# LoRA rows gathered in one indirect DMA, bias carried by a spare LoRA row, a second bank for the second layer-1 product, last batches reordered and the last store split

**Profile.** The page is one execution under the profiler, slowest core; times in us unless marked ns, Lnnn a source line. Parts: engine busy times, 40 slices in busy tenths (PEclk is TensorE's granted clock), DMA queues, the critical chain, the costliest instruction groups (busy, mean ns, idle before and its releaser), DMA issues.

```text
span 104.7 us, 1681 instructions
## 1 busy us (share of the span) xinstructions
PE 96.1 (92%) x564; PEld 79.9 (76%) x564; DVE 62.3 (59%) x195; ACT 34.9 (33%) x70; POOL 13.4 (13%) x18
## 2 busy tenths in 40 slices
PE   3999999999649999996999999999999999999950
PEld 1468999994215659566988998998998998999940
DVE  1100062742395037999799689978968964456860
ACT  0040341012080292672078058148238303221010
POOL 0480035000058036300000000000000000000000
PEclk9999999999995999999999999999999999999995
DMA  2999999999985069004994391020011002020004
GB/s 46 378 247 272 304 386 419 425 407 416 329 346 241 0 206 394 6 3 135 415 383 175 56 391 59 0 82 18 0 52 48 6 19 81 3 100 0 0 27 174
DMA packets 4606, 18.46 MB, mean 176 GB/s; under 512 B 628, under 2 KB 628, under 8 KB 3574
## 3 DMA queue, kind: packets, MB, share of 16 engines
q1 hardware_dynamic: 3284, 15.94, 41.6%
q10 hardware_dynamic: 1250, 2.29, 6.1%
q0 software_dynamic: 64, 0.13, 0.9%
HBM read 16.26 MB, written 2.10 MB: 175 GB/s over the span
## 4 chain that ended last, share of the span: by engine, by line
PE 83%; DVE 8%; issue 4%; ACT 1%; DVEq 0%
PE bank L714 8%; PE bank L778 7%; PE bank L780 7%; PE bank L779 7%; PE bank L664 6%; PE bank L636 5%; PE bank L730 4%; PE bank L725 4%; PE bank L772 3%; PE bank L646 3%; PE bank L785 3%; DVE xT L554 2%; PE bank L760 2%; PE bank L732 2%; PE bank L727 2%
## 5 line engine op out<-in xcount | busy, mean ns | idle before, releaser
L778 PE MATMUL bank<-mix1h,yTh 128*128 128x256 f32 (+1 forms) x52 | 16.2, 311 | 0.0
L780 PE MATMUL bank<-mix1h,yTl 128*128 128x256 f32 (+1 forms) x52 | 16.1, 309 | 0.0
L779 PE MATMUL bank<-mix1l,yTh 128*128 128x256 f32 (+1 forms) x52 | 16.0, 307 | 0.0
L714 PE MATMUL bank<-cond1f,xT 128*128 128x512 f32 x24 | 12.7, 656 | 2.4 <-issue 2.4
L532 DVE TENSOR_TENSOR cond1l<-cond1f,cond1h 128x1024 fp32r<-128x1024 f32 x10 | 12.2, 1222 | 1.1 <-ACT cond1h L342 0.8
L342 ACT CAST cond1h<-cond1f 128x1024 fp32r<-128x1024 f32 x10 | 10.5, 1048 | 0.0
L778 PEld LDWEIGHTS bank<-mix1h,yTh 128*128 128x128 f32 x52 | 9.8, 189 | 0.0
L779 PEld LDWEIGHTS bank<-mix1l,yTh 128*128 128x128 f32 x52 | 9.8, 189 | 0.0
L780 PEld LDWEIGHTS bank<-mix1h,yTl 128*128 128x128 f32 x52 | 9.8, 188 | 0.0
L714 PEld LDWEIGHTS bank<-cond1f,xT 128*128 128x128 f32 x24 | 4.5, 208 | 6.5 <-issue 6.5
L382 ACT ACTIVATE ex<-low 128x8 f32<-128x8 f32 x8 | 1.7, 209 | 23.3 <-DVE low L481 23.3
(11 more groups left out here) (110 smaller groups left out, 187.5 us busy)
## 6 DMA issues: line engine op xcount, KB each, us to landing
cond1f<-cond_dram SPq DMA_DIRECT2D x8, 1024.0 KB, 5.8
xT<-xT_dram SPq DMA_DIRECT2D x4, 512.0 KB, 6.6
xn<-xn_dram SPq DMA_DIRECT2D x4, 512.0 KB, 6.1
out_dram<-out_sb ACTq DMA_DIRECT2D x8, 256.0 KB, 2.0
mix1f<-mix_dram SPq DMA_DIRECT2D x1, 784.0 KB, 12.6
head<-head_dram SPq DMA_DIRECT2D x1, 768.0 KB, 5.8
mix1f<-mix_dram SPq DMA_DIRECT2D x1, 512.0 KB, 13.4
head<-head_dram SPq DMA_DIRECT2D x1, 502.0 KB, 3.8
```

What stands on the lines that cost most here:

```text
L714: last = mm(y_ps[:], xT[:, b, k], cond1f[b][:, k], start=k == 0, stop=k == K - 1)
L778: mm(ps, yTh[b % 2][:, k], h[:, k], start=k == 0, stop=False, skip_group_check=True)
L779: mm(ps, yTh[b % 2][:, k], l[:, k], start=False, stop=False, skip_group_check=True)
L780: return mm(ps, yTl[b % 2][:, k], h[:, k], start=False, stop=k == K - 1, skip_group_check=True)
```

**Old kernel.**

| what | value |
|---|---|
| measured time, median of 3 runs | 105.94 us (104.57 to 106.24) |
| time of the profiled execution | 106.41 us |
| its span, first to last instruction | 104.7 us |
| mean granted TensorE clock | 0.974 |
| TensorE matmuls busy | 96.1 us (92%), 564 instructions |
| VectorE busy | 62.3 us (59%), 195 instructions |
| ScalarE busy | 34.9 us (33%) |
| GpSimd busy | 13.4 us (13%) |
| chain that ended last | TensorE 83%, VectorE 8%, issue 4%, ScalarE 1% |
| lora loads, issue to landing | 4.7 to 5.1 us, eight DMAs issued from 3.0 to 5.3 us |
| last DVE addition begins, last PE matmul ends | 101.47 us, about 101.5 us |

**Task.**

```python
def block0(x, slot, W, b, As, Bs, A0, B0, Wr):
    c = einsum('bti,oi->bto', x, W) + b
    h = einsum('bti,bir->btr', x, As[slot])              # R = 16, slot: 8 indices into 32
    c = c + 2.0 * einsum('btr,bro->bto', h, Bs[slot])
    logits = c @ Wr.T                                    # 4 experts
    gates = softmax over the top 2 logits, else 0
    mid = einsum('tf,erf->ter', c, A0)
    return x + sum_e gates * einsum('ter,eor->teo', mid, B0) * 4.0

def block1(x, slot, V, Wb, bb, Wg, A1, B1):
    y = einsum('bsi,boi->bso', x, V[slot])               # a whole 512 x 512 matrix per batch
    route_w = top 2 of softmax(y @ Wg.T), renormalised   # 8 experts
    h = einsum('bnd,erd->bner', y, A1)
    return x + y @ Wb.T + bb + einsum of (h * route_w) with B1
```

**Patch.** The eight LoRA loads become one indirect DMA on GpSimd over 128 partitions, with row indices computed on VectorE from a small table. Head is loaded in three pieces instead of two, the first x load is issued behind it, and the up0 load (now one DMA of a doubled array) is issued after all x. WARM falls from 3 to 2. The bias is no longer seeded by matmuls: its folded row is copied onto a spare row of own_lora, which meets a column of ones in h0. Batch 1's y gets bank 2. q0_batch(7) is done in one piece and the h0 transposition and q0_lora of the second unit come earlier. GpSimd's mix subtraction waits until hw0 of the second unit is written. At the end the transposition of y of the last batch and the mix products of the last two batches are reordered, and the last batch is finished and stored in two halves, one from SyncE and one from ScalarE.

```diff
     CB = D - OA
     NP = NB // 2
     NR = NB - 2
-    WARM = 3
+    WARM = 2
     LORA_SCALE = 2.0
     FFN0_SCALE = 4.0
 
...
         low1 = head[:, C_LOW1:C_MINE]
         mine = head[:, C_MINE:C_BASE]
         base0 = head[:, C_BASE:C_BASE + K * D].rearrange("p (k d) -> p k d", k=K)
-        slots = sb("slots", [1, 2 * NB], i32)
+        sidx = sb("sidx", [P, 2], i32)
+        idx = sb("idx", [P, 1], i32)
+        slots = sb("slots", [1, NB], i32)
         lora = sb("lora", [NB * R, 2 * D])
         loraBT = sb("loraBT", [P, K, P])
         warm = sb("warm", [P, D])
         yTf = warm[:].rearrange("p (k t) -> p k t", k=K)
-        biasx = loraBT
-        biasq = sb("biasq", [T, Q0])
+
+        BROW = (2 * R, 0)
+        biasx = sb("biasx", [P, K, BROW[0] + 1])
         own_lora = sb("own_lora", [P, NB, Q0])
 
         left = sb("left", [P, K, NP, R + Q0 + R])
...
         loraAT_ps = bank[0]
         loraBT_ps = bank[1]
         loraq_ps = bank[2][:, 0:Q0]
-        biasq_ps = bank[3][:, 0:Q0]
+        biasq_ps = bank[3][0:BROW[0] + 1, 0:Q0]
         fold_ps = [bank[i][:, 0:2 * Q0].rearrange("p (k q) -> p k q", k=2) for i in (4, 7)]
         W0 = 2 * (R + Q0)
         q0_ps = [bank[i][:, 0:(b1 - b0) // 2 * W0].rearrange("p (j w) -> p j w", w=W0)
...
         hw0T_ps = [bank[3], bank[4], bank[7]]
         HWU = [(0, 2), (2, 6), (6, NB)]
         delta0_ps = [[bank[2], bank[3]], [bank[3], bank[7]], [bank[3], bank[7]], [bank[3], bank[3]]]
-        y_ps = bank[0]
+        y_ps = [bank[2] if b == 1 else bank[0] for b in range(NB)]
         yT_ps = bank[1]
         hw1T_ps = bank[2]
         outA_ps = [bank[5][:, 0:CA], bank[6][:, 0:CA]]
         outB_ps = [bank[4][:, 0:CB], bank[7][:, 0:CB]]
 
+        sidx_in = sem("sidx_in")
         slots_in = sem("slots_in")
-        head_in = [sem(f"head_in{c}") for c in range(2)]
+        idx_ready = sem("idx_ready")
+        lora_in = sem("lora_in")
+        HEAD = [(0, C_BASE + D), (C_BASE + D, C_BASE + 3 * D), (C_BASE + 3 * D, C_BASE + 4 * D)]
+        head_in = [sem(f"head_in{c}") for c in range(len(HEAD))]
         x_in = [sem(f"x_in{j}") for j in range(NP)]
         xn_in = [sem(f"xn_in{j}") for j in range(NP)]
         up0_in = sem("up0_in")
...
         hw1T_lo = sem("hw1T_lo")
         out_done = sem("out_done")
         out_ready = sem("out_ready")
+        stored_last = [sem(f"stored_last{c}") for c in range(2)]
         stored = [sem(f"stored{s}") for s in range(2)]
-
-        lora_of = {"sp": range(0, 3), "act": range(3, 6), "pool": range(6, 8)}
-        lora_in = {who: sem(f"lora_in_{who}") for who in lora_of}
-
-        def load_lora(eng, who):
-            for b in lora_of[who]:
-                s = eng.value_load(slots[0:1, b:b + 1], min_val=0, max_val=lora_dram.shape[0] - 1)
-                eng.dma_start(lora[b * R:(b + 1) * R], lora_dram[bass.ds(s, 1)].rearrange("s r n -> (s r) n")
-                              ).then_inc(lora_in[who], 16)
 
         block = ctx.enter_context(nc.Block())
 
         @block.sync
         def _(sp):
-            at = C_BASE + D
-            sp.dma_start(head[:, 0:at], head_dram[:, 0:at]).then_inc(head_in[0], 16)
-            sp.dma_start(head[:, at:], head_dram[:, at:]).then_inc(head_in[1], 16)
-            sp.wait_ge(slots_in, 16)
-            load_lora(sp, "sp")
+            for c, (c0, c1) in enumerate(HEAD):
+                sp.dma_start(head[:, c0:c1], head_dram[:, c0:c1]).then_inc(head_in[c], 16)
 
             def load_x(j):
                 sp.dma_start(xT[:, 2 * j:2 * j + 2], xT_dram[:, 2 * j:2 * j + 2]).then_inc(x_in[j], 16)
...
                 sp.dma_start(mix1f[:, cols], mix1_dram[:, cols]).then_inc(mix1_in[c], 16)
 
             load_x(0)
+            sp.wait_ge(slots_in, 16)
+            sp.wait_ge(idx_ready, 1)
             load_x(1)
-            for c in range(2):
-                sp.dma_start(up0f[c * U0:(c + 1) * U0], up0_dram).then_inc(up0_in, 16)
             load_x(2)
             load_x(3)
+            sp.dma_start(up0f[:], up0_dram).then_inc(up0_in, 16)
             load_cond(0)
             load_cond(1)
             load_mix(0)
             load_mix(1)
             load_cond(2)
             sp.dma_start(up1f[:], up1_dram).then_inc(up1_in, 16)
-            sp.wait_ge(pads_set, 3)
+            sp.wait_ge(pads_set, 7)
             for row in (U0, U0 + 32):
                 sp.dma_start(biasf[row:row + 1], bias1_dram).then_inc(bias1_in, 16)
             load_xn(0)
...
             load_xn(3)
             load_cond(6)
             load_cond(7)
+            sp.wait_ge(out_ready, 2 * NB - 1)
+            sp.dma_start(out_dram[NB - 1, :, 0:OA], out_sb[1][:, 0:OA]).then_inc(stored_last[0], 16)
 
         @block.gpsimd
         def _(pool):
             TT = nc.gpsimd.tensor_tensor
 
-            pool.wait_ge(slots_in, 16)
-            load_lora(pool, "pool")
-            nc.gpsimd.memset(h0[0][:], 0.0).then_inc(pads_set, 1)
-            nc.gpsimd.memset(h0[1][:], 0.0).then_inc(pads_set, 1)
+            pool.wait_ge(idx_ready, 1)
+            nc.gpsimd.indirect_dma_start(lora[:], None, lora_dram, bass.IndirectOffsetOnAxis(ap=idx[:, 0:1], axis=0)
+                                         ).then_inc(lora_in, 16)
+            for u in range(2):
+                nc.gpsimd.memset(h0[u][:], 0.0).then_inc(pads_set, 1)
             pool.wait_ge(pads_set, 2)
+            for u in range(2):
+                nc.gpsimd.memset(h0[u][:, BROW[u] // R, 0:1], 1.0).then_inc(pads_set, 1)
+            pool.wait_ge(pads_set, 4)
             nc.gpsimd.memset(biasf[U0:2 * U0], 0.0).then_inc(pads_set, 1)
             nc.gpsimd.memset(up0l[U0:2 * U0].bitcast(fp32), 0.0).then_inc(pads_set, 1)
             nc.gpsimd.memset(hw0Tb[U0:2 * U0].bitcast(fp32), 1.0).then_inc(pads_set, 1)
 
-            pool.wait_ge(pads_set, 5)
+            pool.wait_ge(pads_set, 7)
             pool.wait_ge(up0_hi, 1)
             TT(up0l[0:U0], up0f[0:U0], up0h[0:U0].bitcast(fp32), ALU.subtract).then_inc(up0_lo, 1)
             TT(up0b[0:U0], up0f[0:U0], up0h[0:U0].bitcast(fp32), ALU.subtract).then_inc(up0b_lo, 1)
             pool.wait_ge(up0_lo, 1)
             pool.wait_ge(up0b_lo, 1)
+            pool.wait_ge(hw0_ready, 6)
             for c in range(2):
                 pool.wait_ge(mix1_hi, c + 1)
                 half = slice(c * K // 2 * CA, (c + 1) * K // 2 * CA)
...
         @block.scalar
         def _(act):
             copy = nc.scalar.copy
+            act.dma_start(sidx[:], sidx_dram).then_inc(sidx_in, 16)
             act.dma_start(slots[:], slots_dram).then_inc(slots_in, 16)
-            act.wait_ge(slots_in, 16)
-            load_lora(act, "act")
 
             def left_fold(c):
                 src = fold_ps[c].rearrange("p k (a q) -> p k a q", a=1)
...
             def h0_copy(u):
                 b0, b1 = UNIT[u]
                 act.wait_ge(x0_done, u + 1)
-                act.wait_ge(pads_set, 2)
+                act.wait_ge(pads_set, 4)
                 for p in range(2):
                     copy(h0[u][:, b0 + p:b1:2], q0_ps[u][:, :, p * (R + 2 * Q0):p * (R + 2 * Q0) + R]
                          ).then_inc(h0_ready, 1)
...
             act.wait_ge(loraBT_done, 1)
             copy(loraBT[:], loraBT_ps[:].rearrange("p (k t) -> p k t", k=K)).then_inc(loraBT_ready, 1)
             left_fold(0)
-            act.wait_ge(up0_in, 32)
-            copy(up0h[:], up0f[:]).then_inc(up0_hi, 1)
             h0_copy(0)
             h0T_copy(0)
+            act.wait_ge(up0_in, 16)
+            copy(up0h[:], up0f[:]).then_inc(up0_hi, 1)
 
             def cond_hi(b, half):
                 p = b % 2
...
                 act.wait_ge(y_done, b + 1)
                 if b >= 2:
                     act.wait_ge(yT_done, b - 1)
-                copy(y_sb[b % 2][:], y_ps[:]).then_inc(y_ready, 1)
+                copy(y_sb[b % 2][:], y_ps[b][:]).then_inc(y_ready, 1)
 
             def yT_hi_copy(b):
                 act.wait_ge(yT_done, b + 1)
...
             hwT_hi(NB - 3)
             yT_hi_copy(NB - 2)
             y_copy(NB - 1)
+            yT_hi_copy(NB - 1)
             store(NB - 3)
-            yT_hi_copy(NB - 1)
             exp1(NB - 2)
             hwT_hi(NB - 2)
             exp1(NB - 1)
             hwT_hi(NB - 1)
             store(NB - 2)
-            store(NB - 1)
+            act.wait_ge(out_ready, 2 * NB)
+            act.dma_start(out_dram[NB - 1, :, OA:D], out_sb[1][:, OA:D]).then_inc(stored_last[1], 16)
             for p in range(2):
-                act.wait_ge(stored[p], 16 * (NB // 2))
+                act.wait_ge(stored[p], 16 * (NB // 2 - p))
+            for c in range(2):
+                act.wait_ge(stored_last[c], 16)
 
         @block.vector
         def _(dve):
             TT = nc.vector.tensor_tensor
             nc.vector.memset(warm[:], 0.0).then_inc(warm_zero, 1)
+            dve.wait_ge(sidx_in, 16)
+            nc.vector.scalar_tensor_tensor(idx[:], sidx[:, 0:1], float(R), sidx[:, 1:2], ALU.mult, ALU.add
```

(112 more changed lines are left out.)

**Outcome.** Slower: a run takes 9.5% more time than it did.

The changed kernel takes 115.4 us (median of 4 runs, 114.52 to 115.93) against 106.09 us for the kernel before (median of 4, 104.57 to 106.24). The ratio is 1.0948, with a 95% interval of 1.0818 to 1.1077: clearly slower, and outside the predicted range on the far side. Medians and ranges in this document are of all runs; ratios and their intervals are of the fast runs alone, which is why a ratio can differ from that of the medians. The profiled execution took 115.06 us and spans 113.0 us, where the one before spans 104.7 us.

A forecast was written before the change was run, and what follows sets the result against it. TensorE was taken as the bound, busy almost without a break; gains of 1.9 (front), 4.0 (middle), 0.5 and 0.2 (end) less 0.7 (routing) sum to 5.9 us, thus 100.0 us, 8 times in 10 between 98.0 and 102.8.

The forecast's parts named there:

- The step that failed: Front of TensorE's path: the gathered LoRA rows are on chip by about 9 us, from one gather issued near 3.5 us.
- way to the other side: Front: gather lands late, near 14 us, stops lower the clock, all gains go, 107 us; no chance of its own given.
- The front term: Start of TensorE's path: half of 1.8 us for two warm-up matmuls, plus 1.0 us of bias seeds; 1.9 us gained.
- It waits for no data: Front of TensorE's path: claimed that TensorE waits for no data there; part of the 1.9 us front gain.
- The term against it: First unit's routing: up0's subtractions on GpSimd fall into it, and TensorE takes its result without slack; 0.7 us lost.
- The middle term: Second y product: its own bank removes a 2.43 us stop and 1.6 us of low clock behind it; 4.0 us gained.
- The end: After the last matmul: halves overlap one addition and shorten the store, 0.5 us; reordering hides more, 0.2 us in the sum.

**Why the prediction was wrong.**

**The main cause.** The changed kernel is slower (115.4 us against 106.1 us) because its LoRA rows, fetched by one gather, reach the chip at 14.0 us, while TensorE needs them at 8.9 us. TensorE stands still for 5.1 us, and behind that stop its clock is at half speed until about 36 us. With the eight direct loads put back, ahead of x, and everything else left as changed the kernel took 103.7 us; with the gather alone put into the kernel before it took 111.3 us, against 105.75 us.

**The step that failed** was that the rows would be on chip "by about 9 us, which one gather issued near 3.5 us should manage". Both halves were wrong. The gather was issued at 5.3 us, because the table of 128 rows with two integers each, from which the row indices are computed, took 4.06 us to land; I had judged it by the small table of slots, on which the kernel before acts at 2.1 us. And the gather took 8.7 us from issue to landing, where I had counted about 5.5 us. The reason is what is issued beside it: 1.5 MB of x, and up0 and more behind them, on the same DMA engines, which moved 370 GB/s while TensorE stood still. With these loads held back until the gather had landed, it took 4.93 us and landed at 10.1 us, and the kernel took 105.97 us. The Trainium skill, "DMA: Bandwidth & Descriptors", section "Issuing engines are not separate DMA queues", says that DMAs of all issuing engines run on the same 16 DMA engines and interleave; the runs agree that the loads get in each other's way, with 8.70 us against 4.93 us. The same page, section "SWDGE vs HWDGE vs iDMA", has each DMA engine take turns between its queues. An estimate by equal turns in bytes, from this trace's 0.52 MB at half of about 400 GB/s, would be 2.6 us behind the end of the issue at 6.4 us, thus about 9 us; the measured landing at 14.0 us says that the gather did not get such a share. It landed when some 4.2 MB had moved, about as much as had been issued by the end of its own issue (1.3 MB of head, 2.1 MB of x, 0.5 MB of its own, and 0.3 MB of up0, issued right behind it, which itself landed only at 15.9 us). With the loads held back it landed when about 2.4 MB had moved, again what had been issued. This looks like standing in one line with the bytes issued before it, but no run tested how the DMA engines divide themselves.

**What a stop costs** was the second error. I had named this very way to the other side, a late gather whose stop lowers the clock, at 107 us, and thought it unlikely. It came, and it cost more: half the clock held from within the stop to about 36 us, long after TensorE was busy again. Filled with six idle matmuls, the same wait for the same late gather gave a kernel of 108.3 us, 7.1 us less than 115.4 us; the stretch from the LoRA transpositions to the first mix product fell from 30.7 to 23.9 us, and to 22.5 us with twelve of them. The loss of 12.3 us before the first y product divides so: the transpositions begin 2.6 us later, and from them to the first y product it takes 21.7 us, where the kernel before took 12.0 us and the one with twelve idle matmuls, at full clock, took 13.8 us. So about 7.9 us are half clock, and the 1.8 us that are left would have been lost at full clock too, most of them in the wait for the first routing. The Trainium skill, "TensorE: Matmul & The Clock Gate", section "What's actually happening", describes two states of the clock, half when the array has been little busy and full when it has been busy. The granted clock of 0.50 and of 1.00 agrees; that it stayed at 0.50 for over 20 us of unbroken matmuls does not fit that description, and here the trace decides.

**The front term (1.9 us gained by fewer warm-up matmuls and by dropping the matmuls that seeded the bias)** would not have come in full either. TensorE's own work did shrink, by more than the term: it is ready for the LoRA rows at about 8.9 us, or at 8.75 us with the direct loads, instead of 11.3 us. But with the direct loads the rows land at 10.1 us and the shortened front stops 1.4 us for them; its first q0 product begins 1.3 us earlier, at 12.93 instead of 14.19 us. "It waits for no data" was true of the kernel before and stopped being true by the shortening itself.

**The term against it (0.7 us, up0's subtractions in the first routing)** had the right mechanism and was too small. With the direct loads two operations of the routing on VectorE took 1.05 and 1.23 us beside GpSimd's subtractions instead of 0.18 and 0.16 us, TensorE waited 1.45 us for the routing, its clock then went to 0.54 for some 3 us, and the stretch grew by 2.75 us. In the changed kernel itself it is hidden, since TensorE at half clock needs longer than the routing.

**The middle term (4.0 us gained, by giving y of batch 1 its own PSUM bank, which removes a stop of 2.43 us and the low clock behind it)** was right in size and in the main in mechanism: the stretch from the first y product to the first mix product fell from 13.16 to 9.00 us, and to 9.01 us with the direct loads. The prediction put it all down to the bank. The bank alone, in the kernel before, brings 2.9 us of it, since TensorE then waits 0.68 us for a copy of y and 0.39 us for the second routing, and a time 0.9823 of that before (103.4 us). The other 1.3 us appear only together with the new orders around it, which were not tried alone.

**The end (0.7 us gained, by a last store in two halves and a new order of the last products)** brought nothing. From the first mix product to the end of the span it is 68.12 us before and 68.26 us after; with the new end and the direct loads it is 68.18 us, with the old end and the second bank alone 68.19 us. The time from the start of the last addition's matmul to the end fell a little (101.15 to 104.7 us before, 109.74 to 113.0 us after, so 0.3 us), and the new order, in which TensorE waits 0.32 us for the last routing, takes about that back.

**Without the gather** the forecast would have missed too, though by little: with the direct loads the kernel took 103.7 us, above the range's upper bound of 102.8. Its span is 2.6 us shorter than the one before (102.1 against 104.7 us): 1.3 us gained at the front, 2.75 us lost up to the first y product, 4.15 us gained in the middle, nothing at the end.

**What stays open.** When a stop brings half clock, and for how long, is not settled. The clock recovered within 4 us behind the stop of 2.63 us in the kernel with the gather alone, and not in over 20 us behind the stop of 5.1 us. Nor does the length of the stop decide alone whether it falls: behind a stop of 2.43 us, for the shared bank in the kernel before, it averaged 0.58; behind one of 2.46 us, with the loads held back, it stayed at 1.00; and the same stop of 1.55 us was followed by 1.00 with twelve idle matmuls ahead and by a fall to 0.50 with six. Of the changed kernel's four runs one, of 115.93 us with a span of 113.8 us, shows a mean clock of 0.997 and is as slow as the rest. It has no trace, so why it is as slow is not known; the account of the half clock rests on the other three and on the runs with the wait filled.

**What to carry to other kernels.**

A load that the critical path waits for must be judged by its landing, with all that is issued beside it, and not by its issue or its size: put it ahead of the bulk loads, or hold these back, and don't let its address depend on another small load. When TensorE's early work is shortened, check which load then becomes the limit. A stop of a few us on TensorE must be priced with the clock that may follow it: here between nothing and about 8 us. Idle matmuls that keep TensorE busy through the wait can be worth more than they cost.

**What the hardware showed that was not expected.**

- A load of 128 rows of 8 bytes took 4.06 us to land, next to head's loads; a single short row of slots was readable 1.2 us after its issue.
- The half clock lasted from 12.5 to about 36 us, with TensorE busy from 14 us on; after a stop of 2.63 us in the kernel with the gather alone, it was over within 4 us, and after one of 2.46 us, with the loads held back, it did not come at all.
- The gather's 0.52 MB took 8.70 us with x and up0 issued beside it and 4.93 us without.
- Twelve matmuls on zeros in a wait of 5 us, themselves 10.3 us long, left the kernel about 3.5 us faster in three of four runs; six, filling the wait and no more, made it 7.1 us faster.
- Some of VectorE's small operations took over 1 us when they met a subtraction of 1.25 us on GpSimd, and ended about when it ended: 1.23 us for 128x8 elements, 0.16 us otherwise.
